# Second attention: the reciprocal of the softmax denominators made on ScalarE and GpSimd instead of VectorE

## The edit

The denominators d are no longer inverted by VectorE. ScalarE makes a guess g = exp(-ln d), two operations of 128x64; GpSimd makes one Newton step, g (2 - d g), three operations of 128x64, ahead of each of its products. The guess of a unit stands in ScalarE's list behind the numerators two units later. An activation table set that holds both functions is named once at the stage's start. VectorE keeps its sum and loses the reciprocal.

```diff
+        log_den, guess, step = sb("log_den", [P, DENS, HQ]), sb("guess", [P, DENS, HQ]), sb("step", [P, DENS, HQ])
+        twos = sb("twos", [P, HQ])
...
+            act.preload_act_table_set("natural_log_exp_and_others")
...
+            def guesses(b, i, u):
+
+                n = b * N + 2 * i + u
+                slot = (2 * i + u) % DENS
+                act.wait_ge(den_ready, n + 1)
+                act.activation(log_den[:, slot, :], den[:, slot, :], ACT.Ln).then_inc(log_ready, 1)
+                act.wait_ge(log_ready, n + 1)
+                act.activation(guess[:, slot, :], log_den[:, slot, :], ACT.Exp, scale=-1.0).then_inc(guess_ready, 1)
...
             def body(b, par, first, last, ahead):
                 numerators(b, 0, 0)
+                if not first:
+                    guesses(b - 1, U - 1, 0)
                 numerators(b, 0, 1)
+                if not first:
+                    guesses(b - 1, U - 1, 1)
                 if ahead:
                     step_xnT(b + 2)
                 numerators(b, 1, 0)
+                guesses(b, 0, 0)
                 if ahead:
                     q.take_part(act, b + 2, par, 0, q_ps, ps_b, bq)
                 numerators(b, 1, 1)
+                guesses(b, 0, 1)
...
                 numerators(b, 3, 1)
+                guesses(b, 2, 1)
                 take_o(2 * b)
                 if not last:
                     step_v(b + 1, 1 - par)
...
             def probabilities(b, i, u):
...
-                pool.wait_ge(rden_ready, b * N + 2 * i + u + 1)
+                n = b * N + 2 * i + u
+                slot = (2 * i + u) % DENS
+                pool.wait_ge(guess_ready, n + 1)
+                pool.tensor_tensor(step[:, slot, :], den[:, slot, :], guess[:, slot, :], ALU.mult).then_inc(step_ready, 1)
+                pool.wait_ge(step_ready, n + 1)
+                pool.tensor_tensor(step[:, slot, :], twos[:, :], step[:, slot, :], ALU.subtract).then_inc(twice_ready, 1)
+                pool.wait_ge(twice_ready, n + 1)
+                pool.tensor_tensor(rden[:, slot, :], step[:, slot, :], guess[:, slot, :], ALU.mult).then_inc(rden_ready, 1)
+                pool.wait_ge(rden_ready, n + 1)
                 pool.tensor_tensor(pr[:, i, :, qs].rearrange("p h q -> p q h"), ex[:, i % 2, qs, :],
...
-                dve.wait_ge(den_ready, n + 1)
-                dve.reciprocal(rden_n, den_n).then_inc(rden_ready, 1)
```

More of the change, by code:

```diff
@@ L986, in attend_heads @@
         oT_ready, y_ps, x_ready, mv_kept = sem("oT_ready"), sem("y_ps"), sem("x_ready"), sem("mv_kept")
+        log_ready, guess_ready, step_ready, twice_ready = (sem(n) for n in ("log_ready", "guess_ready", "step_ready", "twice_ready"))
+        twos_ready = sem("twos_ready")
         v_biased, x_biased = sem("v_biased"), sem("x_biased")
@@ L1110, in body @@
                 numerators(b, 2, 0)
+                guesses(b, 1, 0)
                 if not first:
@@ L1113, in body @@
                 numerators(b, 2, 1)
+                guesses(b, 1, 1)
                 if ahead:
@@ L1116, in body @@
                 numerators(b, 3, 0)
+                guesses(b, 2, 0)
                 if ahead:
@@ L1126, in _ @@
             batches(act, body)
+            for u in range(2):
+                guesses(B - 1, U - 1, u)
             take_o(2 * B - 1)
@@ L1131, in _ @@
             pool.memset(aggr[:, :, :, :], 0.0).then_inc(mv_kept, 2)
+            pool.memset(twos[:, :], 2.0).then_inc(twos_ready, 1)
             pool.memset(va[:, :, :, :, :], 0.0).then_inc(zeros_ready, 1)
@@ L1159, in _ @@
             pool.wait_ge(misc_in, 16 * 4)
+            pool.wait_ge(twos_ready, 1)
             def body(b, par, first, last, ahead):
@@ L1201, in denominators @@
                 dve.wait_ge(e_ready, n + 1)
-                den_n, rden_n = den[:, (2 * i + u) % DENS, :], rden[:, (2 * i + u) % DENS, :]
-                dve.tensor_reduce(den_n, ex[:, i % 2, HQ * u:HQ * (u + 1), :], AX.X, ALU.add)\
+                dve.tensor_reduce(den[:, (2 * i + u) % DENS, :], ex[:, i % 2, HQ * u:HQ * (u + 1), :], AX.X, ALU.add)\
                     .then_inc(den_ready, 1)
```

## The computation

```python
def _L1_xattn_ref(query, key, value, Wq, bq, Wk, bk, Wv, bv, Wo, bo):
    b, s, _ = query.shape
    Q = (query @ Wq.T + bq).reshape(b, s, 16, 16).transpose(0, 2, 1, 3)
    K = (key @ Wk.T + bk).reshape(b, s, 16, 16).transpose(0, 2, 1, 3)
    V = (value @ Wv.T + bv).reshape(b, s, 16, 16).transpose(0, 2, 1, 3)
    scores = jnp.einsum('bhqd,bhkd->bhqk', Q, K) / 4
    probs = jax.nn.softmax(scores, axis=1)
    attn = jnp.einsum('bhqk,bhkd->bhqd', probs, V)
    return attn.transpose(0, 2, 1, 3).reshape(b, s, 256) @ Wo.T + bo

x = x + _L0_xattn_ref(_layernorm(x), ctx, ctx, mask, ...)
x = x + _L0_ffn_ref(_layernorm(x), ...)
x = x + _L1_xattn_ref(_layernorm(x), ctx, ctx, ...)
x = x + _L1_ffn_ref(_layernorm(x), ...)   # 8 experts, top 2
```

## Where the time went without the edit

| what | value |
|---|---|
| time, median of 3 runs | 1710.15 us (1705.14 to 1710.94) |
| the profiled execution | 1709.37 us, span 1707.5 us |
| stage of the second attention | first reciprocal at 668.2 us, last at 1094.6 us |
| 720 to 780 us, busy: PE / DVE / ACT / POOL | 49.95 / 53.63 / 33.96 / 41.54 us of 60 |
| 840 to 900 us, busy: PE / DVE / ACT / POOL | 46.70 / 50.68 / 32.47 / 38.67 us of 60 |
| 720 to 1020 us, POOL idle until `c_rden` of DVE | 92.5 us, 65 times |
| 720 to 1020 us, PE idle until `c_q_stacked` by DMA | 31.7 us, 11 times |
| ScalarE copy 128x256 (`c_oT`), mean | 381 ns |
| 720 to 1020 us, DVE: `c_den` / `c_mxb`, mean of one | 1208 / 1192 ns |

### Its profile

One profiled execution on the slowest core, in us unless ns is written; L12 is line 12 of the kernel. 1 busy time (PEld: TensorE's weight loads), 2 busy tenths in 40 slices (PEclk: granted clock), 3 DMA queues, 4 the chain that ended last, 5 costly groups with the idle time before them and its releaser, 6 DMA issues. The chain is left out here.

```text
span 1707.5 us, 38263 instructions
## 1 busy us (share of the span) xinstructions
PE 1410.8 (83%) x12961; PEld 1182.6 (69%) x12990; DVE 1198.4 (70%) x2886; ACT 900.7 (53%) x1879; POOL 1084.9 (64%) x826
## 2 busy tenths in 40 slices
PE   2698998998868866888788887584799999999996
PEld 2476776777646644656555554383799999999996
DVE  3587787887748844989798989659555565556563
ACT  1576777777633334655555554220355555555563
POOL 4787877877415522767576766503677777777774
PEclk8899999999979987999899998757899999999998
DMA  6556465565410014534343443094487877787774
GB/s 208 154 152 207 146 195 188 161 199 162 143 32 0 0 58 103 124 97 110 96 107 106 105 108 93 14 368 155 147 225 202 223 207 218 209 212 216 204 224 112
DMA packets 113212, 255.59 MB, mean 150 GB/s; under 512 B 12480, under 2 KB 72128, under 8 KB 106880
## 3 DMA queue, kind: packets, MB, share of 16 engines
q1 hardware_dynamic: 72432, 151.31, 30.4%
q0 software_dynamic: 37440, 102.26, 22.1%
q10 hardware_dynamic: 3280, 1.25, 0.3%
HBM read 193.70 MB, written 61.08 MB: 149 GB/s over the span
## 5 line engine op out<-in xcount | busy, mean ns | idle before, releaser
L1155 POOL TENSOR_TENSOR c_pr<-c_ex,c_rden 128x1024 f32<-128x1024 f32 x128 | 254.1, 1987 | 159.4 <-DVE c_rden L1208 147.0
L2003 PE MATMUL e_ps_y<-e_w_high,e_hT 128*128 128x256 f32 x1248 | 231.6, 285 | 10.9 <-DMA e_w_low<-weights_low,low_at 10.3
L1987 PE MATMUL e_ps_h<-e_rowsT,e_w_high 128*128 128x256 f32 x1248 | 238.3, 284 | 2.2 <-DMA e_w_low<-weights_low,low_at 2.2
L335 ACT ACTIVATE a_pr<-a_masked,a_nmx 128x256 f32<-128x256 f32 x512 | 216.8, 498 | 11.2 <-DVE a_nmx L486 11.2
L1820 ACT ACTIVATE e_h<-e_ps_h,e_b_now 128x256 f32<-128x256 f32 x312 | 129.5, 465 | 168.4 <-PE e_ps_h L1987 154.4
L486 DVE CUSTOM_DVE_ANT_0 a_masked<-a_ps_s,a_mask_f 128x256 f32<-128x256 f32 x512 | 186.4, 420 | 37.9 <-PE a_ps_s L650 31.7
L1189 DVE TENSOR_REDUCE c_mxb<-c_ps_s 128x64 bf16<-128x1024 f32 x128 | 152.2, 1190 | 77.1 <-PE c_ps_s L1309 73.7
L1987 PEld LDWEIGHTS e_ps_h<-e_rowsT,e_w_high 128*128 128x128 f32 x1248 | 200.7, 192 | 2.8 <-issue 2.8
L1878 POOL DMA_INDIRECT e_w_low<-weights_low,low_at x156 | 163.4, 1047 | 61.8 <-issue 36.6
L2003 PEld LDWEIGHTS e_ps_y<-e_w_high,e_hT 128*128 128x128 f32 x1248 | 191.2, 189 | 14.7 <-issue 14.3
L1069 ACT ACTIVATE c_ex<-c_ps_s 128x1024 f32<-128x1024 f32 x128 | 131.4, 1027 | 123.4 <-PE c_ps_s L1318 123.2
(11 more groups left out here) (224 smaller groups left out, 3183.6 us busy)
## 6 DMA issues: line engine op xcount, KB each, us to landing
a_w_whole<-in_w SPq DMA_DIRECT2D x16, 1024.0 KB, 7.4
weights_low<-a_w_low SPq DMA_DIRECT2D x16, 1024.0 KB, 5.6
w<-in_w SPq DMA_DIRECT2D x8, 2048.0 KB, 22.6
k_parts<-a_k_parts SPq DMA_DIRECT2D x16, 384.0 KB, 2.7
q_parts<-a_q_parts SPq DMA_DIRECT2D x16, 384.0 KB, 5.9
a_k_stacked<-k_parts SPq DMA_DIRECT2D x16, 384.0 KB
a_q_stacked<-q_parts SPq DMA_DIRECT2D x16, 384.0 KB, 9.2
k_parts<-c_k_parts SPq DMA_DIRECT2D x16, 384.0 KB, 3.5
```

The lines of the kernel that those rows point to most:

```text
L335: last = act.activation(pr[:, par, QT * i + t, :], masked[:, par, i, t, :], ACT.Exp, bias=nmx[:, par, QT * i + t:QT * i + t + 1], scale=-1.0)
L1155: pool.tensor_tensor(pr[:, i, :, qs].rearrange("p h q -> p q h"), ex[:, i % 2, qs, :], rden[:, (2 * i + u) % DENS, :].unsqueeze(2).to_broa ...
L1987: last = pe.matmul(ps_h[:, f, :], w1_pair((w_high, w_low)[a], p)[:, c, P * (f % 2):P * (f % 2 + 1)], rowsT[b][:, c, :], start=c == 0 and ( ...
L2003: last = pe.matmul(ps_y[:, t, :], hT[a][:, p % 2, i, P * t:P * (t + 1)], w2_pair((w_high, w_low)[b], p)[:, i, :], start=p == 0 and t == 0 ...
```

## Timing with the edit

The edit cost 0.73% of the run time.

The changed kernel takes 1720.83 us (median of 5 runs, 1718.85 to 1723.96) against 1710.15 us before (median of 5 runs too, 1705.14 to 1710.94). The ratio is 1.0073, with a 95% interval of 1.0054 to 1.0093: some 12 us slower, a small loss but clear of the noise. The profiled execution has a span of 1718.9 us against 1707.5, 11.4 us more. It is there at the end of the second attention: the last product of GpSimd ends at 1109.67 us instead of 1097.62, and what follows is only displaced.

What follows compares the result with a forecast made beforehand. The prediction took GpSimd, full and starting late, to bound the second attention: 22.3 us plus about 7 us make a 29.3 us round, some 1.7 us longer, sixteen times, 27 us more, so 1737 us, range 1714 to 1768.

Steps and rivals of the forecast that it cites:

- a lighter VectorE would gain nothing: Second attention: 4.4 us a batch less on VectorE mostly becomes a longer wait for TensorE, itself waiting for the stacked queries.
- the length of the new round: Batch of the second attention: grows by some 1.7 us over about 27.5 us, sixteen times, 27 us in all.
- GpSimd's own work: GpSimd in the second attention: rises from 18.8 us to 29 us a batch, over the old round.
- a path through GpSimd's late start: GpSimd waits for unit (3, 0)'s guess, then 22.3 us of units and biases, about 7 us to next batch: 29.3 us.
- the old 27.5 us: Batch of the second attention before: about 27.5 us, no engine full, closed partly by the transfer of the stacked queries.
- eight times 1.3: GpSimd's three added operations of 64 elements: about 0.33 us each plus some 0.1 us wait, 1.3 us a unit.
- the forecast's 7: Step to the next batch after GpSimd lets go the values: about 7 us, added to 22.3 us.

## Review

### Why the change was slower, and by less than forecast

A round here is the time of one batch in the second attention, from one load of the context to the next. A batch is eight units, and unit (3, 0) is the seventh of them.

**The main cause** is GpSimd. Three dependent operations of 128x64 ahead of each of its 128 products fill it: it works from its first small operation at 671.51 us to the end of its last product at 1109.67 us, and between 720 and 1020 us it waited for a guess once for 0.8 us and in each of the other rounds for 0.08 us. Those 438.2 us have replaced the 428.8 us (668.81 to 1097.62) which the stage took on it before, when it idled for a third of the time. With a start that comes 2.7 us later this makes the 12.0 us by which the last product is late (of which the span shows 11.4). Adding the three operations alone, with the reciprocal left on VectorE and nothing on ScalarE, made the kernel before slower by a ratio of 1.0096 (1.0058 to 1.0135). ScalarE's guess alone, without GpSimd's operations, made no difference: 0.9989 (0.9963 to 1.0015). A fourth operation lengthened GpSimd's stretch by 50.3 us, 128 times the 0.39 us from one to the next.

**That a lighter VectorE would gain nothing was right.** 0.55 us was taken from it in each unit. With only that and the guess, TensorE waited 31.0 us in 300 for the stacked queries against 31.7 us before, and VectorE's wait for scores doubled from 31.6 to 66.1 us. VectorE had the most busy time, 261 of 300 us, and was not what closed the round.

**The step that failed is the length of the new round.** The forecast gave two sums for it: GpSimd's own work, 29 us, and a path through GpSimd's late start, 29.3 us. Both were to lie over the old 27.5 us, so that each round would grow by some 1.7 us, sixteen times, 27 us in all. No growth is there: rounds are 27.60 us after and 27.77 us before. GpSimd rose up to the old round and not over it. Both sums were too large, and either error left alone would still have forecast growth.

*GpSimd's own work* is 3.09 us a unit and 8 x 3.09 + 2.73 = 27.45 us a batch. With the three operations added alone, where no guess can be late, rounds were 27.43 us. The forecast's terms, 18.8 us and eight times 1.3, give 29.2 us. Some 0.6 us of the difference is that 1.99 us, the length of a product's record, was used as its cost: the next record begins 1.91 us after it. Three products in a row in the kernel before show it (timeline):

```profile
1091.90 5.72 POOL L1155 TENSOR_TENSOR c_pr<-c_ex,c_rden 128x1024 f32<-128x1024 f32 x3 [1.76 <-DVE c_rden L1208]
```

They take 5.72 us together, 1.91 each. The small operations are another 0.9 us: 0.32 us each was forecast well (0.33), but the distance from one to the next is 0.39 us, so that three add 1.18 us and not 1.3. The last 0.2 us are the biases and the copy, 2.92 us of records that take 2.73 us. The Trainium skill, page "GPSIMD Engine Reference", section "Elementwise — side-by-side cycle accounting", gives 4497 ns for a tensor_tensor of 2048 elements, 2.2 ns each. At that rate alone 64 elements would be an estimated 0.14 us; the trace has 0.32 us, so by this estimate more than half of it does not go by the elements.

*The path through the late start* was there as forecast, but not its length. The forecast let GpSimd wait for the guess of unit (3, 0), which stands behind the next batch's first numerators, then do six units and the biases (22.3 us; its own terms give 22.5), and then added about 7 us of other engines' work up to the next such guess. The timeline of the kernel after shows this path close:

```profile
883.49 0.32 POOL L1184 TENSOR_TENSOR c_step<-c_den,c_guess 128x64 f32<-128x64 f32 x1
...
904.88 1.12 PE L1367 MATMUL c_ps_o<-c_pr,c_va 128*32 128x128 f32 x32 [0.82 <-POOL c_pr L1190]
...
905.94 1.99 PE L1322 MATMUL c_ps_b<-c_wv,c_ctxT 128*128 128x256 f32 x8
...
907.97 0.66 ACT L1089 ACTIVATE c_va<-c_ps_b 128x256 f32<-128x256 f32 x2 [1.29 <-PE c_ps_b L1322]
...
909.50 1.02 ACT L1074 ACTIVATE c_ex<-c_ps_s 128x1024 f32<-128x1024 f32 x1
...
910.69 0.26 ACT L1084 ACTIVATE c_guess<-c_log_den 128x64 f32<-128x64 f32 x1
...
911.02 0.32 POOL L1184 TENSOR_TENSOR c_step<-c_den,c_guess 128x64 f32<-128x64 f32 x1
```

From 883.49 the six units and the biases take until 904.75, 21.3 us. The other engines' part is 6.3 us, up to 911.02, and not the forecast's 7. One reason for the difference is TensorE's clock: from the start of the matmuls with the values (`c_ps_o`) to the end of the next batch's first numerators it is 5.6 us here and 6.5 us in the kernel before (902.35 to 908.86), and these matmuls alone took 1.12 us here and 1.96 us there, at the lower clock. Together that is 27.53 us, the round of this kernel but for one of 28.3 us, and 0.08 us above GpSimd's own 27.45. So the form of this sum was right, and its two terms were 1.0 and 0.7 us too large: the late start cost 0.1 us a round and not 1.8. That the two paths came out equal within 0.08 us is luck. The path has no slack: in the one long round these matmuls started 0.84 us after the product that they needed (766.39 to 767.23), behind other matmuls at the lower clock, and GpSimd then waited 0.77 us for the guess, as a timeline row shows:

```profile
773.37 0.32 POOL L1184 TENSOR_TENSOR c_step<-c_den,c_guess 128x64 f32<-128x64 f32 x1 [0.77 <-ACT c_guess L1084]
```

**Where the 12.0 us up to GpSimd's last product lie instead**: mostly at the end of the stage. GpSimd's first operation comes 2.7 us later than its first product came before; 1.3 us of it are a table load of ScalarE, which used to lie in an idle stretch and now stands ahead of the first normalization. The rest can be chance: in a kernel that differs from the one before only behind this point, by idle matmuls in a wait of TensorE, GpSimd's first product came at 675.19 us against 668.81. Up to the last load of the context (1016.89 and 1018.93 us) the two kernels are 2.0 us apart. From there to GpSimd's last product it is 80.7 us before and 90.7 us after, and this is the main part of the loss. Before, GpSimd had 25 products left at that point and could take them, in the last batch, as fast as VectorE gave them; after, it had 27 left, each at 3.09 us. The last three products (timeline of the kernel after, cut to them) keep that distance, where the kernel before had 1.91 us:

```profile
1101.56 1.94 POOL L1190 TENSOR_TENSOR c_pr<-c_ex,c_rden 128x1024 f32<-128x1024 f32 x1
...
1104.64 1.95 POOL L1190 TENSOR_TENSOR c_pr<-c_ex,c_rden 128x1024 f32<-128x1024 f32 x1
...
1107.73 1.94 POOL L1190 TENSOR_TENSOR c_pr<-c_ex,c_rden 128x1024 f32<-128x1024 f32 x1
```

**The old round was no fixed length of a transfer.** The forecast took 27.5 us as given. In the round looked at it is 21.1 us from the load of the context to the landing of the stacked queries, and then 6.4 us of TensorE and ScalarE work to the next load; 1.5 us of the latter come from TensorE's low clock after its own 2.9 us wait. With that wait filled by idle matmuls the kernel before fell to a ratio of 0.9893 (0.9845 to 0.9941), with rounds of 26.0 us. With two small operations on GpSimd instead of three, rounds were 25.8 us and the time 0.9952 (0.9922 to 0.9983) of before: TensorE waited 11.2 us in 300 for this transfer instead of 31.7, and the way behind it took 4.9 us. That the slower feed kept TensorE from arriving early is the likely reason, but no run tests it alone. With three operations the matmuls with the values also took 1.12 us, at full clock, but GpSimd's 27.45 us lie above the round this would allow.

### What to carry to other kernels

Before work is moved to an engine with a third of its time idle, add up what one round of it would be, taking the distance between the starts of back-to-back instructions and not their recorded lengths, and compare it with the round, not with the span. Do the same for every closed path that leads through the engine and others, and take the longest; an error of 6% in such a sum, 29.2 us for 27.45, was here the difference between a round that grows and one that does not. If the sum comes out at the old round, the start and the end of the stage, where the old limit was lower, still cost time. Small dependent operations are dear on GpSimd: 64 elements cost 0.39 us a step, a fifth of a product of 1024.

### What the runs showed of the hardware that was not expected

A wait of TensorE cost more than its length. Mean clock granted, PEclk, stands third from the end in these rows of busy time by engine (PE, PEld, DVE, ACT, POOL) from 720 to 1020 us, first of the kernel before:

```profile
720.00:1020.00 300.00, 245.02 (x3336) 173.52 (x3356) 261.04 (x325) 166.55 (x292) 198.57 (x128) 0.93 0.40 103
```

and then of the same kernel with 24 matmuls in the wait for the stacked queries:

```profile
720.00:1020.00 300.00, 273.04 (x3858) 201.01 (x3879) 278.48 (x347) 177.94 (x311) 215.30 (x141) 1.00 0.44 111
```

After 2.87 us of idleness a pair of 128x512 matmuls took 1.04 us, and 0.60 us where the wait had been filled or, with two small operations on GpSimd, was 0.79 us long. The granted clock of just these stretches is 0.50 in the kernel before, which is the lower of the two levels of 1.2 and 2.4 GHz, and 1.00 with the wait filled:

```profile
901.40:902.30 0.90, 0.90 (x6) 0.11 (x3) 0.70 (x1) 0.00 (x0) 0.90 (x1) 0.50 0.46 151
902.40:904.20 1.80, 1.80 (x33) 1.41 (x32) 1.76 (x3) 1.02 (x1) 0.75 (x1) 0.50 0.01 5
```

```profile
898.90:902.00 3.10, 3.10 (x57) 2.37 (x55) 3.06 (x6) 1.41 (x2) 2.04 (x1) 1.00 0.46 157
```

The length of the last wait does not settle it alone: in the changed kernel with two small operations on GpSimd instead of three such a pair took 1.01 us, at 905.80 us, after a wait of only 1.76 us. The Trainium skill, page "TensorE: Matmul & The Clock Gate", section "HAM oscillation — how this bites in real kernels", describes the same: a wait for a transfer lets the clock fall, and the work behind it starts slow in every round. The runs agree (0.50 granted behind the wait), and add that when this work is itself what the next transfer hangs on, the loss repeats: the way from the scores to the next load took 6.2 to 6.8 us in every round between 739 and 1017 us, and about 4.9 us with the wait filled. Filling the wait made the whole kernel faster by a ratio of 0.9893 (0.9845 to 0.9941).
